# Eight cores, pre-activation convolution layer: who centres the branch inputs of image 1, and in which order the engines take the turn between two images

**Profiler page.** The page is one execution under the profiler, slowest core; times in us unless marked ns, Lnnn a source line. Parts: engine busy times, 40 slices in busy tenths (PEclk is TensorE's granted clock), DMA queues, the critical chain, the costliest instruction groups (busy, mean ns, idle before and its releaser), DMA issues.

```text
span 219.7 us, 2964 instructions; the slowest of 8 cores (215.3 to 219.7 us)
## 1 busy us (share of the span) xinstructions
PE 171.0 (78%) x1060; PEld 89.7 (41%) x1060; DVE 182.0 (83%) x238; ACT 125.7 (57%) x142; POOL 100.7 (46%) x113
## 2 busy tenths in 40 slices
PE   0587766766587798989999972999999999999830
PEld 0333333332344444555555541554453553543300
DVE  0449867978889988999999976979999999999960
ACT  2000000000015779898888975447999999999970
POOL 0000000000013686979788357414778778778610
PEclk9999979999999999999999998599999999999995
DMA  5999999999999999999999999844477877877887
GB/s 152 277 334 322 353 318 359 337 347 292 380 324 340 340 376 285 258 367 307 337 301 353 333 300 245 347 198 177 204 310 295 350 312 307 337 312 301 347 316 257
DMA packets 10238, 67.62 MB, mean 308 GB/s; under 512 B 1264, under 2 KB 1264, under 8 KB 2544
## 3 DMA queue, kind: packets, MB, share of 16 engines
q1 hardware_dynamic: 8784, 58.72, 76.4%
q10 hardware_dynamic: 1440, 8.71, 11.3%
HBM read 33.88 MB, written 33.55 MB: 307 GB/s over the span
## 4 chain that ended last, share of the span: by engine, by line
DMA 37%; ACT 18%; PE 18%; DVE 12%; issue 7%; POOL 2%; ACTq 1%; SPq 1%; DVEq 0%
DMA ring<-x 31%; ACT ring L444 9%; PE ps_w L727 7%; DMA out<-ring 7%; DVE ring L610 6%; PE ps_s L714 6%; ACT dcomp L431 5%; ACT ps_h L408 3%; DVE bn L501 3%; POOL dcomp L354 2%; PE ps_f L662 2%; DVE maskb L589 2%; ACTq L294 1%; DVE bn L513 1%; DVE dcomp L582 1%
## 5 line engine op out<-in xcount | busy, mean ns | idle before, releaser
L354 POOL TENSOR_TENSOR dcomp<-dcomp,maskb 128x512 f32<-128x512 f32 x62 | 70.6, 1160 | 29.7 <-DVE maskb L589 29.7
L501 DVE BATCH_NORM_STATS2 bn<-ring 128x6 f32<-128x512 f32 x96 | 61.0, 690 | 22.3 <-DMA ring<-x 22.2
L727 PE MATMUL ps_w<-dcomp,wout 64*128 64x512 f32 x256 | 69.1, 622 | 12.8 <-DVE ring L610 4.3
L444 ACT ACTIVATE ring<-ring,small 128x2048 f32<-128x2048 f32 x30 | 60.0, 1999 | 10.1 <-DVE ring L610 8.0
L610 DVE SCALAR_TENSOR_TENSOR ring<-ring,small,ps_w 128x1024 f32<-128x1024 f32 x47 | 59.6, 1275 | 2.1 <-PE ps_w L727 1.4
L662 PE MATMUL ps_w<-ring,par 128*64 128x256 f32 x256 | 36.5, 433 | 23.3 <-DMA ring<-x 15.2
L727 PEld LDWEIGHTS ps_w<-dcomp,wout 64*128 64x128 f32 x256 | 24.0, 187 | 38.5 <-POOL dcomp L354 21.1
L431 ACT ACTIVATE dcomp<-ps_s,par 128x1024 f32<-128x1024 f32 x31 | 36.9, 1189 | 4.1 <-PE ps_s L714 3.6
L714 PE MATMUL ps_s<-gates,wide 64*128 64x256 f32 x256 | 36.1, 397 | 2.8 <-ACT gates L424 0.7
L714 PEld LDWEIGHTS ps_s<-gates,wide 64*128 64x128 f32 x256 | 25.9, 191 | 23.6 <-issue 19.7
L662 PEld LDWEIGHTS ps_w<-ring,par 128*64 128x64 f32 x256 | 18.9, 153 | 40.0 <-DMA ring<-x 23.1
(11 more groups left out here) (59 smaller groups left out, 46.1 us busy)
## 6 DMA issues: line engine op xcount, KB each, us to landing
ring<-x SPq DMA_DIRECT2D x30, 1024.0 KB, 13.0
out<-ring SPq DMA_DIRECT2D x22, 1024.0 KB, 4.0
out<-ring ACTq DMA_DIRECT2D x8, 1024.0 KB, 14.0
ring<-x SPq DMA_DIRECT2D x4, 512.0 KB, 12.6
out<-ring SPq DMA_DIRECT2D x3, 512.0 KB, 6.1
out<-ring SPq DMA_DIRECT2D x2, 256.0 KB, 5.1
par<-packed ACTq DMA_DIRECT2D x1, 283.5 KB, 11.7
par<-packed ACTq DMA_DIRECT2D x1, 32.0 KB, 7.3
```

The source lines that it names most:

```text
L354: nc.gpsimd.tensor_tensor(d, d, maskb[:, g % MASKS, n], ALU.mult).then_inc(compared, 1)
L444: nc.scalar.activation(chunk(g), chunk(g), ACT.Identity, bias=bias).then_inc(out_ready, 1)
L501: last = nc.vector.bn_stats(bn[:, row:row + 2].rearrange("p r m -> p (r m)"), ring[:, g % RING, n, k].rearrange("p (r f) -> p f r", r=EVEN))
L727: last = nc.tensor.matmul(ps_w[:, n, k], wout[rows, b], dcomp[rows, g % COPIES, n], start=True, stop=True)
```

**Starting point.**

| what | value |
|---|---|
| time, median of 2 runs | 220.89 us |
| the profiled execution, its own time | 221.53 us |
| its span, core 2, the slowest | 219.7 us |
| spans of the 8 cores | 215.3 to 219.7 us |
| granted TensorE clock of the cores | 0.961 to 0.986 |
| busy: PE, DVE, ACT, POOL | 171.0, 182.0, 125.7, 100.7 us |
| HBM, over the span | 307 GB/s |

**Task.**

```python
x = x + conv(gn(x))                                    # x: 16 images, 64 channels, 256 x 256, float32

def gn(v):       # 32 groups of 2 channels: (v - mean) / sqrt(var + 1e-5), over group, rows and columns
def branch(z):   # h = relu(w1 z + b1), 16 channels;  sigmoid(w2 h + b2), 64 channels
def conv(f):
    zt = branch(mean(f, axis=2)); zf = branch(mean(f, axis=3))
    out = einsum('bctf,oc->botf', zf[:, :, :, None] * zt[:, :, None, :], wf) + bf     # one channel
    dcomp = where(out > THRESHOLDS[None, :, None, None], out, 0)                      # 23 thresholds
    out = einsum('bktf,ck->bctf', dcomp, wf2) + bf2
    return out * f
```

**Modification.** Four things change, all for image 1. The four operations of `centre(1)` move from VectorE to ScalarE, which gets a `centre` of its own and computes mean - x where VectorE computed x - mean. The hidden layer then has its sign turned (`relu` subtracts b1 and takes the minimum with 0), and `gate` turns it back with scale = -1. On TensorE, `gain(13, 0)` goes ahead of `squeeze(1)`, and `spread_rstd(1)` ahead of `spread_s(15)`. On VectorE, `relu(1)` moves from the end of g = 12 to behind the first `scale` of g = 13, `weigh(1)` from ahead of the second `scale` of g = 13 to behind it, and `compare(15)` from the end of g = 13 to behind the first `scale` of g = 14.

```diff
@@ -417,11 +417,29 @@
                 nc.scalar.activation(square_1 if b else square, rows, ACT.Square, scale=float(np.sqrt(F)),
                                      accum_out=stat[:, b, 2:3]).then_inc(stat_done, 1)
 
+            def centre(b):
+                act.wait_ge(norm, NORM * (b + 1))
+                nc.scalar.activation(gates[:, b, F:F + NROWS].rearrange("p (r k) -> p k r", k=BLOCKS),
+                                     bn[:, :, 1].rearrange("p (k r) -> p k r", k=BLOCKS), ACT.Identity,
+                                     bias=mean[:, b, 0:1], scale=-1.0).then_inc(zin_done, 1)
+                act.wait_ge(folded, PIECES * CH * (b + 1))
+                nc.scalar.activation(gates[:, b, 0:F], sums[b], ACT.Identity, bias=mean_side[:, b:b + 1],
+                                     scale=-1.0).then_inc(zin_done, 1)
+                act.wait_ge(rstd_done, b + 1)
+                rows_t = slice(0, HALVES * OC)
+                nc.scalar.activation(w1s[:, rows_t], par[:, W1H:W1H + HALVES * OC], ACT.Copy,
+                                     scale=rstd[:, b, 0:1]).then_inc(zin_done, 1)
+                nc.scalar.activation(w1s[:, HALVES * OC:], par[:, W1F:W1F + OC], ACT.Copy,
+                                     scale=rstd[:, b, 1:2]).then_inc(zin_done, 1)
             def gate(b):
+                sign = -1.0 if b else 1.0
                 act.wait_ge(excited_t, b + 1)
-                nc.scalar.activation(u_of(b), over_t[b][:, 0:UROWS], ACT.Sigmoid, bias=b2c).then_inc(gates_t_done, 1)
+                nc.scalar.activation(u_of(b), over_t[b][:, 0:UROWS], ACT.Sigmoid, bias=b2c, scale=sign).then_inc(gates_t_done, 1)
                 act.wait_ge(excited, b + 1)
-                nc.scalar.activation(gates[:, b, 0:F], over_f, ACT.Sigmoid, bias=b2c).then_inc(gates_f_done, 1)
+                nc.scalar.activation(gates[:, b, 0:F], over_f, ACT.Sigmoid, bias=b2c, scale=sign).then_inc(gates_f_done, 1)
 
             def copy_s(g):
                 if g >= COPIES:
@@ -478,6 +496,8 @@
                     squares_of(c)
                 if g == TURN:
                     mean_squares(1)
+                if g == TURN + 1:
+                    centre(1)
                 add_mean(g)
                 if g in FREEING:
                     store(act, g)
@@ -551,12 +571,14 @@
                                         ALU.mult).then_inc(zin_done, 1)
 
             def relu(b):
+                shift, bound = (ALU.subtract, ALU.min) if b else (ALU.add, ALU.max)
                 dve.wait_ge(squeezed, 2 * b + 1)
                 nc.vector.tensor_scalar(hidden[:, b, F:F + T].rearrange("o (m h) -> o h m", h=HALVES),
                                         over_t[b][0:OC].rearrange("o (h m) -> o h m", h=HALVES),
-                                        b1c, 0.0, ALU.add, ALU.max).then_inc(hidden_done, 1)
+                                        b1c, 0.0, shift, bound).then_inc(hidden_done, 1)
                 dve.wait_ge(squeezed, 2 * b + 2)
-                nc.vector.tensor_scalar(hidden[:, b, 0:F], over_f[0:OC], b1c, 0.0, ALU.add, ALU.max).then_inc(hidden_done, 1)
+                nc.vector.tensor_scalar(hidden[:, b, 0:F], over_f[0:OC], b1c, 0.0, shift, bound).then_inc(hidden_done, 1)
 
             def weigh(b):
                 dve.wait_ge(gates_t_done, b + 1)
@@ -637,20 +659,22 @@
                     compare(1)
                 if g == TURN + 1:
                     moments(1)
-                    centre(1)
+                if g == TURN + 2:
+                    relu(1)
+                if g == TURN + 3:
+                    compare(g + 1)
+                scale(g, 1)
                 if g == TURN + 2:
                     weigh(1)
-                scale(g, 1)
-                if g == TURN + 2:
                     out_weights(1)
+                    continue
                 if g + 2 < B * CH:
                     compare(g + 2)
                 if g < len(UNITS):
                     units(UNITS[g])
                 if g == TURN:
                     total(1)
-                if g == TURN + 1:
-                    relu(1)
 
         @block.tensor
         def _(pe):
@@ -752,7 +776,8 @@
             for g in range(B * CH):
                 if g == CH:
                     pe.wait_ge(wout_done, 2 * WOUT)
-                gain(g, 0)
+                if g != TURN + 2:
+                    gain(g, 0)
                 if g == 0:
 
                     spread_s(1)
@@ -763,10 +788,10 @@
                     gain(g, 1)
                 if g == TURN + 2:
                     excite(1)
+                    spread_rstd(1)
                 if g + 2 < B * CH:
                     spread_s(g + 2)
                 if g == TURN + 2:
-                    spread_rstd(1)
                     continue
                 if g == TURN + 1:
                     for _ in range(LAST_FOLDS - 1):
@@ -777,6 +802,7 @@
                 if g not in JOINED:
                     gain(g, 1)
                 if g == TURN + 1:
+                    gain(g + 1, 0)
                     squeeze(1)
                 if g < len(FOLDS):
                     for _ in range(FOLDS[g]):
```

**Forecast.** VectorE was taken to bound the kernel from the turn to the end. Centring won nothing, later starts delayed it by up to 2.3 us, cut for slack to about 1.6 us: 222.5 us, range 220.6 to 224.0 us.

**Effect.** Slower: a run takes 1.4% more time than it did.

The changed kernel takes 224.09 us (median of 11 runs, 223.03 to 225.64) where the kernel before took 220.73 us (median of 10 runs). The ratio is 1.0144, 95% interval 1.0113 to 1.0174, so the change costs 3.2 us (0.0144 x 220.7). A ratio is taken from the fast executions alone and against the kernel before in the same set of runs, as its median differs between sets (220.7 to 222.2 us). The profiled execution took 223.19 us, with a span of 221.4 us on core 1, the slowest, and 218.1 to 221.4 us on the eight cores.

The account below looks back on a forecast made before the run.

Parts of the forecast that it names:

- VectorE sets the pace to the end: From the turn to the end: VectorE is busy 9.70 of 10 us in image 1's output, so its delays move the end.
- centring on ScalarE wins nothing: In the turn: 1.36 us of centring leave VectorE, but it waits for the gain matmuls to about 147.35 us all the same.
- The chain from the late hidden layer to chunk 17's spread: After the turn: excitation about 1 us later, chunk 15's spread 151.11 to about 152.4, comparison and chunk 17's spread about 2.3 later.
- VectorE's waits ahead of the scales of chunks 14 and 15: VectorE stands idle for about 0.7, 0.5, 0.1 and 1.1 us ahead of these scales.
- the 2.3 us: Delay of chunk 15's comparison behind chunk 14's first scale, passed on to chunk 17's spread and chunk 15's second gain.
- the discount: Over the run to the end: the delay of up to 2.3 us, less some for unseen slack, becomes about 1.6 us.
- the later excitation: In the turn: the relu stands behind a scale of 1.28 us, so the excitation starts about 1 us later.
- The way to the other side: Folds end earlier on the last core, 1.36 us are won, the later comparison is absorbed: about 219.6 us; no separate chance.

**Why the prediction was right in kind and short in size.**

It forecast about 1.6 us more (222.5 us), slightly slower, and the change cost 3.2 us, twice as much. The measured 224.09 us is 0.1 us past the top of its range of 220.6 to 224.0 us; by the ratio and the 220.73 us of before it is 223.9 us, just inside.

**The main cause of the 3.2 us** is an order on VectorE and what it holds up. Chunk 15's comparison was put behind chunk 14's first scale, and image 1's hidden layer behind chunk 13's first scale. On every core at full clock VectorE's stretch, from the end of image 1's statistics to its last instruction, takes 70.18 us instead of 68.12. With the comparison alone put back it is 69.00, with the hidden layer alone put back 69.45, with both put back 68.26. So the two are worth 1.92 of the 2.06 us, and they add up. The rest of the 3.2 us, about 1.1 us, is a difference and goes with the granted clock: with the change TensorE idles 0.63 to 0.73 us ahead of the excitation, and 11 of 24 cores with that gap, but none of 24 without it, fell to half clock within 2.4 us behind it, most of them cores whose clock had fallen once already ahead of the turn (9 of 10 such cores, 2 of the other 14). With idle matmuls in the gap and all else as in the changed kernel, the ratio to before is 1.0096 (1.0064 to 1.0128), as much as the 2.06 us make. In each of the three sets of runs whose profile shows half clock there the ratio is 0.3 to 0.5% above what the stretch at full clock gives (1.0144 and 1.0125 against 1.0093, and 1.0072 against 1.0040 with the comparison put back); with the hidden layer put back it is not (1.0063 against 1.0060), and with both put back (1.0031 against 1.0006) the difference lies within the interval of 0.9996 to 1.0066. The intervals of the ratios with the gap and with the gap filled overlap, so the clock's share in time is argued from this agreement and not shown by itself.

**That VectorE sets the pace to the end** was right. Once the turn is over the chain of waits repeats every 6.59 us for two chunks, as it did before, and a delay of the turn reaches the end whole.

**That centring on ScalarE wins nothing**, since VectorE then waits for the gain matmuls, was too kind. VectorE did give up 1.25 us and then waited 0.88 us for the gain. But with centring moved and nothing else, the stretch grew by 0.58 us (68.70 us): ScalarE was copying chunk 14 when the moments were ready, so it began centring 0.64 us after them, and the squeeze came 0.6 us later. The prediction asked only whether VectorE's time was free, not whether ScalarE was. In the full change the squeeze is as late, yet with the comparison and the hidden layer put back only 0.14 us are left. A gain goes ahead of the squeeze there, which would hide the delay; that order was not run alone.

**The chain from the late hidden layer to chunk 17's spread** was named rightly: hidden layer, excitation, spread of chunk 15, comparison, mask, widening. Its sizes, against an undisturbed core of before: excitation 0.45 us later (about 1 predicted), spread of chunk 15 0.89 us later (1.3 predicted), comparison 1.63 us (2.3 predicted), spread of chunk 17 2.08 us (2.3 predicted). VectorE's waits ahead of the scales of chunks 14 and 15 were forecast at 0.7, 0.5, 0.1 and 1.1 us, and are 0.97, 0.66, 0 and 1.16 us. That the 2.3 us stand so near the 2.08 us is in part luck, as one term was too large and another was missed. The missed one stands between the comparison and chunk 17's spread. GpSimd's widening for chunk 17 used to start ahead of a comparison on VectorE and took 0.39 us; now it starts 0.43 us into that comparison and takes 0.86 us. The comparison takes 0.99 us before and 1.04 us now, and 0.75 us where no widening runs beside it. With the comparison of chunk 15 put back, the widening takes 0.40 us. The page "GPSIMD Engine Reference" of the Trainium skill, section "Key points", says that GpSimd shares its interfaces to SBUF with VectorE and contends with some of its instructions; the trace agrees in kind, as the comparison, or both, take longer where they overlap.

**The step that failed most was the discount.** From a delay of up to 2.3 us the prediction took some off "for slack that I can't see" and came to 1.6. There was no such slack: 2.06 us arrived. VectorE was busy 9.7 of 10 us to the end, and nothing absorbed the delay. The second miss was the clock, which the sum had at full speed throughout, though a term of its own, the later excitation, means that TensorE stands idle ahead of it.

**The way to the other side** (the centring is won, the later comparison absorbed by queued work, 219.6 us) did not happen in either half.

**What to carry to other kernels.**

Before moving small operations off the busiest engine, look at what the receiving engine does at the moment when their inputs are ready, and who waits for their outputs; here 1.25 us taken off VectorE made the kernel no faster: it then waited 0.88 us for a gain, and ScalarE began 0.64 us late, being in a 1.19 us copy. An instruction that feeds a long chain through other engines (here a 0.75 us comparison that releases mask, widening, spread and gain) should go ahead of bulk work of the same engine, even at the price of a wait: put back to its place it waited 1.44 us for its input, and the stretch was 1.18 us shorter. And in a stage whose bottleneck is busy to the end, as here, carry a delay through in full; take off slack only where a row shows it.

**What the runs showed of the hardware.**

A gap on TensorE of only 0.64 us in the middle of a busy stretch went with a fall to half clock that cost more than the gap: on the changed kernel's core 2 the granted clock was 0.50 from 148 to 151 us, a spread of 8 matmuls took 1.89 us instead of 1.13 and a gain 1.92 us instead of 1.02, and the stretch was 71.9 us, not 70.2. It hit some cores and not others with the same gaps, 4 of 8 in one execution and 2 of 8 in the next. What the core had behind it counts: of the cores with this gap, 9 of 10 whose clock had fallen once before, about 14 to 17 us earlier, fell again, but only 2 of 14 whose clock had not; with the gap gone, none of 12 that had fallen once fell again. Gaps of that length by themselves don't do it. Two more, of 0.62 and 0.67 us at 151 to 155 us, are there also in the kernel with the first one filled, and one of 0.88 us ahead of the squeeze in the kernel with centring alone, and the clock stayed full in both. What exactly decides it stays open. The page "TensorE: Matmul & The Clock Gate" of the Trainium skill, section "What's actually happening", says that the gate knows half and full speed only, and that where it acts varies between runs of one kernel; the trace agrees (0.50 and 1.00, other cores in the second execution). Its section "Why this matters for your kernels" ties a drop to idle gaps longer than this one; here the measurement differs.

A copy on GpSimd (128x256, float32) that starts 0.43 us into a VectorE comparison (128x1024, bfloat16 out) takes 0.86 us, and 0.39 us where it starts ahead of it. The comparison takes 1.04 us in the one order and 0.99 us in the other, against 0.75 us with no such copy beside it; so the order decides whether the copy is held up too.
